# Two near matmuls one place earlier in TensorE's repeated step

### Which function is being tuned?

```python
q = x + braak_embed[stage][..., None]
x = x + softmax(einsum('bsd,btd->bst', q, f)) @ f            # B=32, S=D=256
ctx    = causal_ema(x, tau_ctx)
gated  = x * sigmoid(concat(x, ctx) @ Wg.T + bg)
h1     = gelu(x @ Wn1.T + bn1)
mod    = 0.5 + sigmoid(h1 @ Wn2.T + bn2)                     # one weight per trace
traces = [causal_ema(gated * mod[d], tau[d]) for d in traces]
temporal = sum_d(traces[d] * softmax(blend)[d])
gate   = sigmoid(temporal @ Wtemp.T + btemp)
soma   = gelu(x @ Wsoma.T + bsoma)
out    = x + layernorm((soma * gate) @ Wout.T) * gamma + beta
```

### What was edited?

In TensorE's `steady`, `near_unit(1)` and `near_unit(7)` (the second and the eighth) change places with what stood before them. No instruction is added, removed or changed in shape, and the other engines keep their order.

```diff
                 t.soma_sums(0)
                 t.near_unit(0)
+                t.near_unit(1)
                 t.scores(0)
-                t.near_unit(1)
                 t.scores(1)
                 t.near_unit(2)
                 t.near_unit(3)
...
                 t.turn_prob(0)
                 t.turn_prob(1)
                 t.near_unit(6)
+                t.near_unit(7)
                 t.temporal(0)
-                t.near_unit(7)
                 t.near_unit(8)
                 t.temporal(1)
                 t.near_unit(9)
```

### What does the profiler show before the change?

The page is one execution under the profiler, slowest core; times in us unless marked ns, Lnnn a source line. Parts: engine busy times, 40 slices in busy tenths (PEclk is TensorE's granted clock), DMA queues, the critical chain, the costliest instruction groups (busy, mean ns, idle before and its releaser), DMA issues.

```text
span 617.5 us, 12594 instructions
## 1 busy us (share of the span) xinstructions
PE 598.2 (97%) x3868; PEld 541.4 (88%) x3868; DVE 560.8 (91%) x1107; ACT 375.5 (61%) x831; POOL 463.9 (75%) x336
## 2 busy tenths in 40 slices
PE   8789999999999999999999999999999999999996
PEld 6677989898998989899898989989899998989795
DVE  5989899999999999899999999999999999999985
ACT  4684565847566584756658475666747566584523
POOL 2629986977878697786879778686977869695781
PEclk9989999999999999999999999999999999999999
DMA  6531040311304031140313104031310403100001
GB/s 235 175 119 35 2 153 37 116 39 48 140 34 151 36 117 36 42 145 34 133 53 107 46 34 153 34 124 56 100 59 34 153 34 120 53 17 2 35 1 69
DMA packets 14928, 48.02 MB, mean 78 GB/s; under 512 B 1938, under 2 KB 2104, under 8 KB 14904
## 3 DMA queue, kind: packets, MB, share of 16 engines
q1 hardware_dynamic: 14904, 47.73, 22.0%
HBM read 39.30 MB, written 8.42 MB: 77 GB/s over the span
## 4 chain that ended last, share of the span: by engine, by line
PE 81%; DVE 11%; issue 3%; ACT 3%; POOL 1%; DVEq 0%; POOLq 0%; ACTq 0%
PE nearP L997 12%; PE recP L1110 9%; PE tailP L1136 7%; PE attP L1022 6%; PE tailP L1212 5%; PE tailP L963 4%; PE attP L974 4%; PE tailP L964 4%; PE tailP L965 4%; PE recP L1171 4%; PE attP L963 3%; PE attP L964 3%; PE attP L965 3%; PE recP L1170 2%; PE recP L1174 2%
## 5 line engine op out<-in xcount | busy, mean ns | idle before, releaser
L395 POOL TENSOR_TENSOR acc<-acc,prod 128x960 f32<-128x960 f32 (+14 forms) x240 | 292.6, 1219 | 111.2 <-DVE prod L1584 98.9
L1584 DVE TENSOR_TENSOR prod<-nearP,gT 128x384 f32<-128x384 f32 (+10 forms) x351 | 175.8, 516 | 29.2 <-PE nearP L997 25.3
L997 PE MATMUL nearP<-ms,near 128*128 128x256 f32 (+4 forms) x512 | 153.2, 362 | 2.0 <-DVE prod L1584 0.9
L997 PEld LDWEIGHTS nearP<-ms,near 128*128 128x128 f32 x512 | 89.0, 189 | 15.2 <-issue 1.5
L1110 PE MATMUL recP<-gn,lv 128*128 128x256 f32 x256 | 61.0, 379 | 0.8 <-ACT gn L602 0.8
L1022 PE MATMUL attP<-kT,xT 128*128 128x256 f32 x240 | 59.2, 392 | 0.4 <-DVE xT L1458 0.4
L1022 PEld LDWEIGHTS attP<-kT,xT 128*128 128x128 f32 x240 | 47.2, 197 | 8.9 <-DVE xT L1458 1.3
L1110 PEld LDWEIGHTS recP<-gn,lv 128*128 128x128 f32 x256 | 47.0, 189 | 6.0 <-issue 1.0
L658 ACT CAST x2h<-attP 128x512 fp32r<-128x512 f32 x32 | 18.8, 588 | 50.5 <-PE attP L974 50.4
L674 ACT ACTIVATE prob<-tailP 128x256 f32<-128x256 f32 x60 | 22.4, 380 | 41.0 <-PE tailP L1136 41.0
L1717 DVE TENSOR_TENSOR Hw<-recP,wrep 128x512 f32<-128x512 f32 x64 | 43.6, 682 | 1.8 <-PE recP L1110 0.3
(11 more groups left out here) (203 smaller groups left out, 1786.1 us busy)
## 6 DMA issues: line engine op xcount, KB each, us to landing
xT<-in_x_chn SPq DMA_DIRECT2D x16, 512.0 KB, 4.2
kT<-in_f_chn SPq DMA_DIRECT2D x16, 512.0 KB, 6.1
kn<-in_f_pos SPq DMA_DIRECT2D x16, 512.0 KB, 3.4
xn<-in_x_pos SPq DMA_DIRECT2D x16, 512.0 KB, 3.4
out<-y SPq DMA_DIRECT2D x15, 512.0 KB, 2.7
bias<-bias_rows SPq DMA_DIRECT2D x15, 256.0 KB, 5.3
prod<-in_weights SPq DMA_DIRECT2D x1, 640.0 KB, 6.7
last_weights<-in_weights SPq DMA_DIRECT2D x1, 512.0 KB, 4.3
```

The costliest lines, as they stand in the source:

```text
L395: pool.tensor_tensor(d, d, src, ALU.add).then_inc(near_pool, 1)
L997: ins = pe.matmul(p[:, at:at + CHN * k], near[:, j, t * P:(t + 1) * P], ms[:, pr, :].rearrange("p (c k) -> p c k", k=CH)[:, :, 0:k], start ...
L1584: dve.tensor_tensor(dst, src, gv, ALU.mult).then_inc(near_dv, 1)
```

### How long did it take before?

| | before |
|---|---|
| median of 3 runs | 619.65 us (618.62 to 619.88) |
| profiled execution, its own time | 619.27 us |
| its span in the profile | 617.5 us |
| TensorE matmuls busy | 598.2 us (97%) |
| VectorE busy | 560.8 us (91%) |
| GpSimd busy | 463.9 us (75%) |
| ScalarE busy | 375.5 us (61%) |
| TensorE, all waits for ScalarE's soma (L963 <- L609) | 1.3 us in 6 waits, longest 0.3 |
| VectorE, all waits for near matmuls | 25.3 us in 61 waits |
| granted TensorE clock, mean | 0.996 |

### What did the forecast say?

TensorE, 97% busy, was taken to bound the repeated step. 0.20 us saved behind temporal(0), less a 0.05 to 0.1 us chain slip, made likeliest 0.16 in each of 14 steps: 2.2 us, to 617.4 us, range 615.8 to 619.4.

### What happened to the run time?

About level: a run takes 0.42% less time than it did.

| | before | after |
|---|---|---|
| median | 619.09 us (5 runs, 618.62 to 619.88) | 616.49 us (5 runs, 616.32 to 616.73) |
| profiled span | 617.5 us | 614.8 us |
| TensorE matmuls busy | 598.2 us | 597.1 us |
| VectorE busy | 560.8 us | 560.7 us |
| VectorE, all waits for near matmuls | 25.3 us in 61 waits | 23.7 us in 54 waits |

The ratio is 0.9958, 95% interval 0.9948 to 0.9969: 2.60 us faster. The forecast was 617.4 us, 2.2 us faster, in a range of 615.8 to 619.4.

What follows compares the result with a forecast made beforehand.

Steps and rivals of the forecast that it cites:

- A wait of about 0.3 us recurs ahead of temporal(0): TensorE ahead of temporal(0), each repeated step: about 0.3 us empty until ScalarE's first soma gelu ends.
- Leaving the score matmuls costs TensorE 0.19 us each time: TensorE around the two score groups: about 0.19 us per exit, one exit instead of two, so temporal(0) is reached earlier.
- The eighth near matmul takes the place so freed: TensorE ahead of temporal(0): near unit 7, estimated 0.20 us, fills the place freed by near unit 1's move.
- 0.20 us shorter behind temporal(0): TensorE's stretch behind temporal(0), on the path: 0.20 us shorter in each step without near unit 7.
- The scores end later and the chain to the gelu slips by 0.05 to 0.1 us: scores(0) ends 0.23 us later, so the chain from VectorE's minimum to gelu slips 0.05 to 0.1 us, some perhaps absorbed.
- Net 0.16 us a step, 2.2 us: Likeliest net gain in each of 14 steps, within 0.1 to 0.2 us; 2.2 us in all, giving 617.4 us.
- The way to slower: VectorE thrown back 0.23 us, near unit 7 waiting, temporal(0) 0.3 us later: 621.0 us; chance of slower 0.07.

### Why the gain came, and which step of the prediction failed

The main cause: in each of the 14 repeated steps TensorE stood empty for about 0.3 us ahead of temporal(0), held by a chain through VectorE (minima of the scores) and ScalarE (exponentials, a table load of 1.28 us, the soma gelu). The seventh near matmul, the last thing ahead of temporal(0), had 0.59 us to itself, where the sixth, of the same shape and also behind transposes, takes 0.31 (260.35 to 260.66). The eighth near matmul (448 columns, 0.23 us) now runs in that gap, and the stretch behind temporal(0), where TensorE's own length sets the step, is shorter by as much. With this move alone the kernel took 616.20 us against 619.48 (ratio 0.9948, 0.9935 to 0.9962); the whole change has 0.9958 (0.9948 to 0.9969). These are starts on TensorE in the sixth step of each trace, in us:

| kernel | near unit 0 to temporal(0) | temporal(0) to temporal(1) | temporal(0) to the next near unit 0 | end of gelu to temporal(0) | time against before |
|---|---|---|---|---|---|
| before | 8.05 | 1.88 | 28.10 | 0.14 | |
| whole change | 8.10 | 1.65 | 27.88 | 0.15 | 0.9958 |
| eighth near matmul moved alone | 8.05 | 1.65 | 27.88 | 0.15 | 0.9948 |
| second near matmul moved alone | 8.10 | 1.89 | 28.11 | 0.14 | 1.0007 |
| seventh near matmul twice, ahead of temporal(0) | 8.05 | 1.87 | 28.09 | 0.14 | 0.9998 |
| eighth near matmul twice, behind temporal(0) | 8.04 | 2.11 | 28.33 | 0.14 | 1.0049 |

The first stretch doesn't follow TensorE's work, and temporal(0) always starts 0.14 to 0.15 us behind the gelu's end; the stretch behind follows TensorE's work one for one, and none of TensorE's other waits in the table of waits of before comes more than twice. Two near matmuls need 0.31 + 0.23 = 0.54 of the 0.59 us, so the gap is all but used up.

The sixth step is one of the shorter ones. In the kernel before, and with the eighth near matmul moved alone, near unit 0 to temporal(0) takes 8.05 or 8.12 us, mostly in turns; with the second near matmul ahead of the scores every step behind the first takes 8.10 to 8.13. Twelve of the 14 steps are a loop of two that runs six times: the longer ones are the first of the two, and the last two steps, behind the loop, are both short. The difference is there already on VectorE, which starts its first instruction of the step (L1667) 0.64 us behind the one before in the shorter (253.27 to 253.91) and 0.73 in the longer (289.43 to 290.16). Its cause stays open.

Point by point:

- *A wait of about 0.3 us recurs ahead of temporal(0), ended by the soma gelu.* It did, and it was the cause. The table of waits showed only 6 of them, 1.3 us in all: the first step and the five longer ones. It counts from the modelled end of the matmul ahead, which is shown until 261.46 + 0.48 = 261.94 and leaves 0.11 us in a shorter step, not listed, and 0.18 in a longer one, listed. The distance of the starts, 0.59 us where 0.31 is needed, showed it in every step.
- *Leaving the score matmuls costs TensorE 0.19 us each time, and the new order leaves them once, not twice, so TensorE comes to temporal(0) earlier.* This step failed. With the second near matmul moved alone, near unit 0 to near unit 2 took 3.72 us, against 3.73 before, and the time was 1.0007 of before (0.9998 to 1.0016); the seventh near matmul started 7.46 us behind the first in both. The 0.19 us was a misreading of one row. Behind one half's scores (four fp32 matmuls, eight records) the near matmul was shown for 0.59 us from 255.77, where the same shape behind other fp32r matmuls takes 0.39. Its start was shown 0.2 us early, over the last score matmul, which is shown to end at 254.23 + 1.89 = 256.12. Sixteen score records in a row then take 3.26 us start to start, two groups of eight 1.54 each: the missing 0.18 us turns up there. The chain of work, where the trace is followed from the shown end of one piece to that of the next, has the near matmul between the scores at 256.12 to 256.35, the same 0.23 us as any other. The Trainium skill, page Perfetto Trace Analysis, section Tensor Engine Instruction, has the shown start of a matmul as the begin of its data prefetch, ahead of its execution, and its end as an estimate. The rows agree: the pair of starts alone misled, the sum over the whole stretch did not.
- *The eighth near matmul takes the place so freed.* It went into the gap that was there already: moved alone it left near unit 0 to temporal(0) at 8.05 us. No room had to be made. That is why the forecast of the time came near although the step above failed: the sum had no term for it.
- *0.20 us shorter behind temporal(0).* It was 0.23 (1.88 to 1.65). The 0.20 was scaled down by columns from the 0.23 of a 512-column near matmul, but 448 columns take as long: 259.76 to 260.00 in the trace of before.
- *The scores end later and the chain to the gelu slips by 0.05 to 0.1 us, some of it perhaps absorbed.* In the shorter steps it slipped by 0.05 us (8.05 to 8.10), in the longer ones by nothing, as VectorE's minimum came later there anyway. So a step, over twelve of them, grew by only 0.03 us: from 36.18 to 36.21 with the second near matmul moved alone, and from 35.95 with the eighth moved alone to 35.99 with both.
- *Net 0.16 us a step, 2.2 us.* Measured: 0.20 us a step in the trace, 2.60 us by the medians. The sum, 0.20 less 0.04, was too small at its first term and a little too large at its second: 0.23 less 0.03.
- *The way to slower (VectorE thrown back by the whole 0.23 us, the eighth near matmul waiting for its buffer).* VectorE's first minimum slipped by 0.07 us (2.31 to 2.38 from near unit 0), and the eighth near matmul started 0.31 us behind the seventh, with its buffer read by 260.56 and its own start at 260.83.

The second near matmul's move thus gained nothing, and by the traces costs 0.03 us a step, some 0.4 us in all. The times alone don't show that cost: the ratios of the whole change and of its better half overlap.

### What carries over to other kernels?

On an engine that is 97% busy, look for the one place where another engine's chain still ends last, by the distance between starts and not by the listed waits alone, and move independent work from behind it to ahead of it: the gain is the place of that work, here 0.23 us a step. Before crediting a reorder with a saved transition, add up the whole stretch from one fixed instruction to another in both orders; a single pair of matmul starts can be off by 0.2 us. To price a gap, issue twice a matmul that merely overwrites its own result, ahead of the wait in one kernel and behind it in another; here the two differed by 3.1 us.

### What did the runs show of the hardware?

- A fp32r matmul behind fp32 ones has its start shown early: 0.59 us shown, behind the scores, against 0.39 for the same shape behind fp32r ones. The four fp32 score matmuls (eight records) take 1.54 us to the shown start of what follows, but 1.89 to their own shown end.
- The place of a near matmul on TensorE didn't shrink from 512 to 448 columns: 0.23 us (254.00 to 254.23) and 0.24 (259.76 to 260.00). One of 384 columns took 0.18 (262.64 to 262.82, after the change).
- A change of ScalarE's tables took its load of 1.28 us and little more: the load starts at 259.01 behind a reading that ends at 258.99, and the gelu starts at 260.30. The Trainium skill, page ScalarE: Activation LUTs, section What ACT_TABLE_LOAD costs, has about 1,283 ns for the load, which agrees, and another 1,380 ns of drain. No such drain stands in this trace; the 1.31 us from reading to gelu decides. That load lies on the chain that holds temporal(0).
